# A graph attention kernel: one evacuation of 128x2048 in place of two of 128x1024

### What does this kernel compute?

```python
def _L0_gnn_ref(x, adj, k, W_gcn, W_att, a_att):
    ...
    h = h_in @ W_att
    e = h @ a_att[:F_] + (h @ a_att[F_:]).T
    att = jnp.where(adj > 0, e, MASK_FILL)
    att = jax.nn.softmax(att, axis=1)
    h_prime = att @ h
    emb = jax.nn.elu(h_prime)
    ...

x = x + _L0_gnn_ref(_layernorm(x, axis=-1), adj, 1, ...)
x = x + _L0_ffn_ref(_layernorm(x, axis=-1)[None], ...)[0]
```

### What does the change do?

`evacuate` returns at odd n. At even n it waits for the transposed pair, then for the products that free both `adjT` buffers, and copies both groups by one ACTIVATE, which raises the semaphore by 2. Everything else in ScalarE's order stays where it is.

```diff
             def evacuate(s, n):
+                if n % GPM:
+                    return
                 k = NG * s + n
                 m = n // GPM
-                if n % GPM == 0:
-                    act.wait_ge(s_tp, NM * s + m + 1)
+                act.wait_ge(s_tp, NM * s + m + 1)
                 if not (isinstance(s, int) and k < NAT):
-                    act.wait_ge(s_mm, k - NAT + 1)
-                act.activation(adjT[:, n % NAT, :], tp8[m % NTP][:, n % GPM, :], ACT.Copy, bias=-FLOOR)\
-                    .then_inc(s_ev, 1)
+                    act.wait_ge(s_mm, k + GPM - NAT)
+                act.activation(adjT[:, n % NAT:n % NAT + GPM, :], tp8[m % NTP][:, :, :], ACT.Copy, bias=-FLOOR)\
+                    .then_inc(s_ev, GPM)
```

### What did one profiled run look like?

The page is one execution under the profiler, slowest core; times in us unless marked ns, Lnnn a source line. Parts: engine busy times, 40 slices in busy tenths (PEclk is TensorE's granted clock), DMA queues, the critical chain, the costliest instruction groups (busy, mean ns, idle before and its releaser), DMA issues.

```text
span 1034.9 us, 18877 instructions
## 1 busy us (share of the span) xinstructions
PE 945.8 (91%) x5941; PEld 724.4 (70%) x5941; DVE 739.5 (71%) x1497; ACT 681.4 (66%) x1121; POOL 205.1 (20%) x139
## 2 busy tenths in 40 slices
PE   3949999999999999999999999999999966758998
PEld 2935567777777777777777777777777633648998
DVE  2999357687787869687786969687786763563665
ACT  1537579878888888878888888878888734000221
POOL 0035002032231313032131313032131231000000
PEclk9859999999999999999999999999999968556999
DMA  9648979999999999999999999999998251321994
GB/s 269 244 163 300 350 286 400 398 374 406 386 390 405 384 407 386 410 384 405 389 387 405 383 407 386 409 385 402 391 389 315 75 183 53 117 87 41 294 291 146
DMA packets 130451, 328.05 MB, mean 317 GB/s; under 512 B 8409, under 2 KB 46681, under 8 KB 130417
## 3 DMA queue, kind: packets, MB, share of 16 engines
q1 hardware_dynamic: 102960, 301.81, 76.7%
q10 hardware_dynamic: 27456, 25.81, 7.4%
HBM read 302.44 MB, written 25.17 MB: 317 GB/s over the span
## 4 chain that ended last, share of the span: by engine, by line
PE 67%; DVE 19%; issue 7%; ACT 3%; ACTq 2%; POOL 1%; DVEq 0%; POOLq 0%
PE acc L906 36%; PE pair L906 12%; PE tp L979 8%; PE pST L906 5%; DVE r L1546 4%; PE tp L1210 3%; DVE mask L1317 2%; DVE lg L1548 2%; DVE r L1554 2%; ACT adjT L821 2%; DVE vst L1276 1%; PE tp L906 1%; PE tp L1034 1%; ACTq L693 1%; DVE xst L1270 1%
## 5 line engine op out<-in xcount | busy, mean ns | idle before, releaser
L821 ACT ACTIVATE adjT<-tp 128x1024 fp32r<-128x1024 uint8 x512 | 493.3, 1034 | 90.6 <-PE acc L906 61.5
L906 PE MATMUL acc<-adjT,ghi 128*128 128x512 f32 x1024 | 434.5, 424 | 14.4 <-ACT adjT L821 10.5
L906 PE MATMUL acc<-adjT,glo 128*128 128x512 f32 x1024 | 403.4, 394 | 0.0
L1317 DVE TENSOR_SCALAR mask<-adj 128x2048 uint8<-128x2048 int32 x256 | 338.0, 1330 | 62.0 <-PE tp L979 60.1
L906 PEld LDWEIGHTS acc<-adjT,ghi 128*128 128x128 f32 x1024 | 193.6, 189 | 77.0 <-ACT adjT L821 24.7
L906 PEld LDWEIGHTS acc<-adjT,glo 128*128 128x128 f32 x1024 | 194.3, 190 | 35.2 <-issue 3.6
L979 PEld LDWEIGHTS tp<-identb,mask 128*128 128x128 bf16 x2048 | 117.7, 99 | 75.1 <-issue 62.3
L979 PE MATMUL tp<-identb,mask 128*128 128x128 bf16 x2048 | 160.0, 222 | 2.1 <-DVE flag L1407 2.1
L615 POOL TENSOR_TENSOR sw<-es,r 128x1024 f32<-128x1024 f32 x32 | 82.2, 2569 | 198.7 <-DVE r L1555 198.7
L900 ACT ACTIVATE inw<-tp 128x512 f32<-128x512 f32 x32 | 19.1, 597 | 95.1 <-PE tp L1210 95.1
L589 POOL TENSOR_TENSOR c<-c,expo 128x8 f32<-128x8 f32 x16 | 26.2, 1638 | 269.3 <-ACT c L747 269.3
(11 more groups left out here) (303 smaller groups left out, 950.9 us busy)
## 6 DMA issues: line engine op xcount, KB each, us to landing
adj<-in_adj_dram SPq DMA_DIRECT2D x128, 2048.0 KB, 11.2
slice_weights_scratch<-sw ACTq DMA_DIRECT2D x16, 1024.0 KB, 12.3
swl<-slice_weights_scratch SPq DMA_DIRECT2D x8, 1024.0 KB, 5.9
inT<-slice_weights_scratch SPq DMA_DIRECT2D x8, 1024.0 KB, 6.0
xs<-in_x_dram SPq DMA_DIRECT2D x16, 256.0 KB, 10.8
xin<-in_x_dram ACTq DMA_DIRECT2D x16, 256.0 KB, 14.7
x_scratch<-x ACTq DMA_DIRECT2D x16, 256.0 KB, 10.1
out_dram<-lg SPq DMA_DIRECT2D x16, 256.0 KB, 3.6
```

What stands on the lines that cost most here:

```text
L821: act.activation(adjT[:, n % NAT, :], tp8[m % NTP][:, n % GPM, :], ACT.Copy, bias=-FLOOR)\
L906: return pe.matmul(out_ap, lhsT, rhs, start=start, stop=stop)
L1317: ts(mask[:, h % NMB, :, :], adjb[q % NBUF].rearrange("p (a h j) -> p a h j", a=TA, h=MPQ)[:, :, h % MPQ, :], 0, FLOOR, ALU.is_gt, ALU.add ...
```

### What were the times without the change?

| | |
|---|---|
| time, median of 3 (range) | 1033.96 us (1031.89 to 1034.19) |
| profiled execution: time, span | 1036.61 us, 1034.9 us |
| TensorE matmuls busy | 945.8 us (91%), 5941 |
| VectorE busy | 739.5 us (71%), 1497 |
| ScalarE busy | 681.4 us (66%), 1121 |
| GpSimd busy | 205.1 us (20%), 139 |
| of ScalarE: evacuations of the mask (L821) | 493.3 us, 512 of 1034 ns |
| a middle block (501.1 to 547.0) | 45.90 us, PE busy 45.24, ACT busy 38.11, granted clock 1.00 |
| mean granted TensorE clock | 0.937 |

### What was predicted before the run?

The prediction took TensorE to set the pace in a middle block, with a shorter evacuation lead stalling it; stalls and the later copy, less the vanished wait, summed to 3.3 us a block, 50 us over 15 blocks: 1082 us, range 1058 to 1105.

### Did it help?

Slower: a run takes 1.8% more time than it did.

The kernel after the change takes 1052.11 us (median, 1049.12 to 1056.20) against 1033.85 us: ratio 1.0184, 95% interval 1.0161 to 1.0208. It is 18 us slower, and the interval excludes no change; the forecast was 1082 us, slower by 48 us, with a range that began at 1058.

A forecast was written before the change was run, and what follows sets the result against it.

The forecast's parts named there:

- The pace of a middle block: Middle row block: TensorE sets the pace; ScalarE idles 0.42 us waiting for products between evacuations starting every 2.36 us.
- The copy behind four groups: Block's end: copy of acc comes 1.0 us later, TensorE's transposes cover none of it; cost 1.0 us.
- The 0.59 us wait that goes: TensorE's 0.59 us wait for adjT in a block vanishes, since group 27 is evacuated ahead of the exponential.
- The tanh and square chain: ScalarE's 2.86 us of tanh and squares exceeds the work that fits into a pair; TensorE stalls 1.9 us.
- The budget of 1.0 us a pair: ScalarE work of about 1.0 us fits into a pair: 0.55 us left plus 0.42 us idle; more stalls TensorE.
- The two shorter insertions: Two shorter pieces of ScalarE work, about 1.5 us each (activations and squares), cost 0.5 us each a block.
- The slack itself: Per pair: TensorE wants it about 2.5 us after its evacuation may start; less 1.95 us, 0.55 us is left.
- The sum: All terms together: 3.3 us a block, times 15 blocks, 50 us slower.
- The way to the other side: Rival: slack swallows the insertions, one instruction is cheaper than two, 0.59 us waits vanish: 1025 us; chance of faster 0.05.

### Why the forecast had the direction right and the size wrong

**The main cause.** The kernel is slower because, at the end of each of 15 blocks, ScalarE's copy of the accumulator `acc` stands behind two wide evacuations (four groups) where it stood behind three narrow ones, and TensorE's first product of the next block waits for that copy. From the start of the evacuations to that of the copy are 3.53 us after and 2.73 us before; the difference, 0.80 us, is the growth of a middle block, 46.45 to 47.26 us. With the copy put one place earlier, behind one wide evacuation, the wide kernel took 1023.49 us, 1.05% less than the kernel before; with the narrow evacuations and the copy put behind four of them the kernel took 1050.59 us, beside 1052.11 us for the change. The order of the copy accounts for 9.7 us in the 12 middle blocks, half of the 19.6 us between the two profiled executions; what is known of the rest stands under the sum.

**The pace of a middle block.** It was forecast that TensorE sets the pace and that ScalarE has slack. TensorE is busy nearly all the time, but the length of the block is set by a chain that runs over its end. From a block's first product to ScalarE's second exponential of the slice logits are 35.40 us in both kernels (501.24 to 536.64, and 515.05 to 550.45), from there to the store of the slice weights `sw`, which GpSimd makes of it, 6.57 us in both, then 0.9 us to the first evacuation, then the evacuations (2.73 and 3.53 us), then 0.8 us to the next block's first product. The sum is 46.45 us before and 47.26 us after. TensorE's own work is less: with one wide evacuation ahead of the copy a block took 45.61 us, with no wait at its end. Engines work through their programs in order, so the wait for `sw` holds up the evacuations behind it; with the store moved into the next block the wide kernel took 1040.12 us. The Trainium skill ("TensorE: Matmul & The Clock Gate", Architectural detail: the array is 16× 32×32, not 1× 128×128) calls ScalarE's queue a strict FIFO; the trace agrees, with nothing of ScalarE in the 2.7 us ahead of 557.96 but the store at 557.02.

**The copy behind four groups.** The forecast had the copy come 1.0 us later and TensorE pay for all of it. This step held: the copy comes 0.80 us later in the chain, and the block is 0.81 us longer. TensorE's end of a block itself grew by 1.37 us (the spacing of its transposes there goes from 2.62 to 3.99 us); 0.58 us of that is the next point's gain handed back. The direction of the forecast, in the middle blocks, came out right by this term alone.

**The 0.59 us wait that goes.** TensorE's wait for `adjT` behind the tanh and square chain went, as forecast: with both groups of the pair evacuated ahead of the exponential, the spacing of the transposes there falls from 4.09 to 3.51 us. But it was counted as a gain of the block. Since `sw` and its store kept their distance from the block's start, TensorE only came to the end earlier and waited longer.

**The tanh and square chain, 1.9 us a block.** The forecast was that 2.86 us of other work on ScalarE between two evacuations, less about 1.0 us that fits into a pair, stalls TensorE for the rest. This is the step that failed, the largest term of the sum. In a middle block TensorE's next product starts only 0.25 us late (0.68 us after the transposes at 549.44, in place of 0.43). The budget of 1.0 us a pair was read from an undisturbed stretch, but the pair that this chain falls on isn't one: 1.40 us of logits matmuls stand in TensorE's program at group 23 and let ScalarE fall behind by so much more. With these matmuls moved to group 21 the wide kernel showed a wait of 1.44 us in just that place, and took 1058.04 us, while the narrow kernel with the same shift took 1034.72 us and was not slower. Even there the stall did not add up as the sum had it: the block was 0.47 us longer than with the change alone, because TensorE waited 0.9 us less at its end. The block between the first two copies, which has the tanh and square chain and no logits, shows the forecast wait in the trace of the change itself, 1.47 us:

```profile
173.01 0.50 PE L907 MATMUL acc<-adjT,ghi 128*128 128x512 f32 x1 [1.47 <-ACT adjT L822]
```

**The two shorter insertions, 0.5 us each.** They cost nothing in a middle block: around both, the spacing of TensorE's transposes is the same before and after to 0.02 us. The slack itself was sized about right at 0.55 us:

```profile
519.62 1.89 ACT L822 ACTIVATE adjT<-tp 128x2048 fp32r<-128x2048 uint8 x1 [0.39 <-PE acc L907]
521.72 0.62 PE L980 MATMUL tp<-identb,mask 128*128 128x128 bf16 x8
```

Products start 0.43 us after the start of the transposes ahead of them, so TensorE could have used this evacuation at 522.15, 2.53 us after its start; less 1.88 us, 0.65 us is left. What the forecast left out is, here too, TensorE's other work in the stretch: around the first insertion the transposes are 2.80 us apart and around the second, which has the other logits product, 3.76 us, in place of 2.36. Without that work each would have cost about 0.3 us, an estimate: the evacuations at 528.51 and 536.02 would have been done 0.33 and 0.32 us after they were wanted.

**The sum.** Forecast were 3.3 us a block; measured are 0.81 us in each of 12 middle blocks, 9.7 us. (The sum of 50 us gives 1084 us; the forecast says 1082.) Most of the other half of the 19.6 us lies ahead of them. Up to the first copy it is 1.9 us: 0.8 is two wide for three narrow evacuations, and 1.1 is a later start of the first of them, 132.43 in place of 131.32. With the store of `sw` moved, a change that comes only later in the program, it started at 131.31, so the wide instruction does not explain that part. In the next block it is 4.6 us: 1.47 is the forecast wait for `adjT`, 1.46 the longer wait for the copy (2.24 in place of 0.78 us), and by subtraction about 1.7 is TensorE's work at the lower clock. In the one after it is 2.4 us, 0.8 for the copy and by subtraction about 1.6 for the clock. Why the clock was lower for so long stays open. It was 0.50 behind waits of 3.16 and 2.24 us, but with the store moved the waits were as long and the second had no dip behind it, and with the copy behind four narrow evacuations a wait of 3.24 us had a dip as short as before the change. So the length of the wait alone does not decide it.

**The way to the other side.** The forecast's rival, that the slack swallows the insertions, was right about the insertions in the middle blocks, though not about the time. The way to less time was the place of the copy, which it didn't consider. Whether the 1.05% below the kernel before needs the wide evacuation is not shown: the narrow ones with the copy one place earlier were not run.

### What carries over to other kernels?

Fusing two instructions moves whatever stood between them: list what waits for each thing that is now behind the larger one, and look first at the hand-over between two iterations, where an accumulator is copied out. Slack isn't one number for a loop; read it in the stretch where the extra work falls, with all that the other engine has to do there. And when an iteration's length is the sum of a chain through an in-order engine, a wait that vanishes in mid-iteration comes back at its end, so write the chain from one iteration's start to the next before adding up gains.

### What did the runs show of the hardware?

The granted clock of TensorE did not fall in the middle blocks, where it idled 1.45 us once in 47 us (1.00 throughout). Behind idle stretches of 3.16 and 2.24 us in the early blocks of the kernel after it was 0.50; behind idle stretches of the same lengths with the store of `sw` moved it was 0.65 in the mean over four microseconds and then 1.00 behind the first, and 1.00 throughout behind the second. ScalarE's back-to-back evacuations overlap: 1.88 us of duration but 1.77 us from start to start at 128x2048, and 2.85 us for three of 128x1024 whose mean is 1.03.
